# Audio tower: the inverse roots of three channel norms travel by DMA instead of by TensorE

### Which function is being tuned?

```
def _cnorm(x, g, b):
    m = jnp.mean(x, axis=1, keepdims=True)
    v = jnp.var(x, axis=1, keepdims=True, ddof=1)
    return (x - m) * jax.lax.rsqrt(v + EPS) * g[None, :, None] + b[None, :, None]

h = relu(_cnorm(_conv(x, conv0_w, conv0_b, 5, 3), n0_w, n0_b))
h = relu(_cnorm(_conv(h, conv1_w, conv1_b, 4, 2), n1_w, n1_b))
h = relu(_cnorm(_conv(h, conv2_w, conv2_b, 2, 1), n2_w, n2_b))
h = relu(_cnorm(_conv(h, conv3_w, conv3_b, 2, 1), n3_w, n3_b))
f = jnp.transpose(h, (0, 2, 1))
```

### What does the change do?

- `bcast`, the three bf16 parts (four VectorE operations a round) and the selecting matrices with their set-up are gone. SyncE stores the 8 rows of `rs` in DRAM (two DMAs) once the root is made, and reads each of the seven rows that are needed back, repeated over 128 partitions (256 KB each), into a ring of `NWIDE = 3` SBUF tiles `RB`; a slot is filled again once its tile is normalised.
- The two PSUM banks of `RB` go to conv0, which now has four banks instead of two.
- `variances` moves from behind conv1 of the round's first clip to its ninth matmul. The four reciprocals move from clip 2's low parts to clip 1's; the root moves from ahead of clip 3's ReLUs into clip 2's.
- SyncE's program is cut by rounds. The order of normalising and splitting changes, and so do the places of the preparation for the next 16 clips; `inverse` and the second split of the weights are cut into pieces that stand between low parts.

```
+NWIDE = 3
-    P0, V, RB = bank[0:2], bank[4], bank[5:7]
+    roots_of = nc.dram_tensor("roots", (2 * GS, T1), F32, kind="Internal").ap()
+    P0, V = bank[0:2] + bank[5:7], bank[4]
...
     def sync(sp):
...
+        def roots_stored(g):
+            sp.wait_ge(rs_done, g)
+            for turn in range(2):
+                sp.dma_start(roots_of[turn * GS:(turn + 1) * GS, :], rs[turn:P:VROWS, :]).then_inc(roots_out, 16)
+
+        def wide(g, n, tile):
+            at = norms_before(g) + n
+            group, turn = lane_of(tile)
+            if n == 0:
+                sp.wait_ge(roots_out, 32 * g)
+            until(sp, n_done, at - NWIDE + 1)
+            src = bass.AP(roots_of.tensor, roots_of.offset + (turn * GS + group) * T1, [(0, P), (1, T1)])
+            sp.dma_start(RB[:, at % NWIDE, :], src).then_inc(wide_in[at % NWIDE], 16)
...
+            rows(0)
+            if has(g, "batch"):
+                roots_stored(g)
+            wides(0, 3)
+            rows(1)
+            if g % SET_GROUPS == SET_GROUPS - 1 and set_at(g) + 1 < NSETS:
+                load_x(set_at(g) + 1)
+            rows(2)
+            wides(3, 5)
+            rows(3)
+            wides(5, 7)
+            rows(4)
...
     def scalar(act, ahead_steps):
...
+        def batch_roots(g):
+            act.wait_ge(iv_done, g * 4)
+            until(act, n_done, norms_before(g))
+            nc.scalar.activation(rs[:, :], iv[:, :], ACT.Sqrt).then_inc(rs_done, 1)
...
-                for t in range(2):
+                for t in range(3):
                     for r in range(4):
                         relu0(g * 4 + (t + 1), (t + 1) % 2, r)
-                        if r == 1 and step_at(g, t):
+                        if r == 1 and t == 1 and has(g, "batch"):
+                            batch_roots(g)
...
-            if has(g, "batch"):
-                act.wait_ge(iv_done, g * 4)
-                until(act, parts_done, g * 4 - 6)
-                nc.scalar.activation(rs[:, :], iv[:, :], ACT.Sqrt).then_inc(rs_done, 1)
...
     def vector(dve, ahead_steps):
...
-            dve.wait_ge(spread, at + 1)
+            dve.wait_ge(wide_in[at % NWIDE], 16 * (at // NWIDE + 1))
...
-            nc.vector.tensor_tensor(N[:, slot, :], RB[norms_par(g, par, n)][:, :], sums_of(1 - par, tile), ALU.mult)\
+            nc.vector.tensor_tensor(N[:, slot, :], RB[:, at % NWIDE, :], sums_of(1 - par, tile), ALU.mult)\
...
+            elif batch:
+                between = inverse_variances(g)
...
                 for r in range(4):
                     low0(g * 4 + 1, 1, r)
...
+                    if r >= 1:
+                        pull(between, 1)
+            pull(between, 5)
...
-            if batch:
-                dve.wait_ge(rs_done, g)
-                nc.vector.tensor_copy(mt[:, :], rs[:, :]).then_inc(parts_done, 1)
-                dve.wait_ge(parts_done, g * 4 - 3)
-                nc.vector.scalar_tensor_tensor(rr[:, :], mt[:, :], minus[:, 0:1], rs[:, :], ALU.mult, ALU.add)\
-                    .then_inc(parts_done, 1)
...
-                nc.vector.tensor_copy(mt[:, :], rr[:, :]).then_inc(parts_done, 1)
...
-                nc.vector.scalar_tensor_tensor(RS[:, :], mt[:, :], minus[:, 1:2], rr[:, :], ALU.mult, ALU.add)\
-                    .then_inc(parts_done, 1)
...
-            for n in range(9):
-                if n < len(norms):
-                    normalise(g, par, n, norms[n])
-                if 0 <= n - 2 < len(norms):
-                    split(g, par, n - 2, norms[n - 2])
-                if n >= 5 and conv1:
+            for n in range(8):
+                for part in NORM_ORDER[n]:
+                    if part < len(norms):
+                        normalise(g, par, part, norms[part])
+                for part in SPLIT_ORDER[n]:
+                    if part < len(norms):
+                        split(g, par, part, norms[part])
+                if n in (1, 4) and step_at(g, 2 + n // 4):
+                    quadratic(step_at(g, 2 + n // 4))
+                if n >= 4 and conv1:
...
     def tensor(pe, ahead_steps):
...
-            until(pe, h0_low, at - 1)
+            until(pe, h0_low, at - 3)
...
-            until(pe, n_done, norms_before(g) + (n - 1))
-            nc.tensor.matmul(RB[norms_par(g, par, n)][:, :], selB[:, row_of(tile), :], RS[:, :], start=True, stop=True).then_inc(spread, 1)
...
+                if s == 0 and has(g, "batch"):
+                    f[8] = lambda: variances(g - 1, 1 - par)
...
-            if has(g, "batch"):
+            if g >= NG:
                 variances(g - 1, 1 - par)
...
             elif g == NG:
-                for pieces in (0, 1, 1, 1, 1):
-                    spread_next()
-                    pull(ahead_steps, pieces)
-                conv3(g, {4: spread_next, 8: spread_next})
+                pull(ahead_steps, 4)
+                conv3(g, {})
...
+NORM_ORDER = ((0, 1), (), (2, 3), (4,), (5,), (6,), (), ())
+SPLIT_ORDER = ((0,), (1,), (2,), (3,), (4,), (5,), (6,), ())
```

More of the change, by code:

```diff
@@ L134, in tiles_of @@
     return tiles(g) if isinstance(g, int) else full
-BASE = (("F", [P, B * T3], F32), ("cols", [P, NCOLS], F32), ("ident", [P, P], F32), ("minus", [P, 2], F32),
+BASE = (("F", [P, B * T3], F32), ("cols", [P, NCOLS], F32), ("ident", [P, P], F32),
         ("bc", [P, 3], F32))
@@ L141 @@
 CONV_FIRST = (("wc23", [P, 2, 8, P], F32R), ("W0", [P, P], F32R), ("selV", [P, 2, VROWS], F32),
-              ("selB", [P, NTILE, P], BF16), ("RS", [P, T1], BF16), ("vs", [P, T1], F32), ("iv", [P, T1], F32),
-              ("rs", [P, T1], F32), ("rr", [P, T1], F32), ("mt", [P, T1], BF16))
+              ("vs", [P, T1], F32), ("iv", [P, T1], F32), ("rs", [P, T1], F32), ("RB", [P, NWIDE, T1], F32))
 BOTH_SECOND = (("A0", [P, 2, 2, 4, T1 + 2], F32R), ("Y1", [P, 2, GS, T1], F32), ("Fp0", [P, 2, DM], F32R),
@@ L152 @@
             ("onesC", [P, P], F32), ("w0", [RROWS, 2, P], F32), ("w0k", [RROWS, 4], F32), ("w0m", [RROWS, 2], F32),
-            ("w0t", [RROWS, 2, P], F32), ("w0p", [RROWS, P], F32R), ("part0", [RROWS, 3], F32),
-            ("rows_of", [P, NTILE], F32))
+            ("w0t", [RROWS, 2, P], F32), ("w0p", [RROWS, P], F32R), ("part0", [RROWS, 3], F32))
 TAPS = (("wraw", [P, 16, P], F32), ("wmean", [P, 16], F32))
@@ L339, in __init__ @@
         self.rs_done = sem("rs_done")
-        self.parts_done = sem("parts_done")
-        self.spread = sem("spread")
+        self.roots_out = sem("roots_out")
+        self.wide_in = [sem(f"wide_in{i}") for i in range(NWIDE)]
         self.n_done = sem("n_done")
@@ L395, in convolutions @@
 def convolutions(nc, a, sb, s, bank):
-    F, cols, ident, minus, bc, W1, wc1, R, wc23 = sb["F"], sb["cols"], sb["ident"], sb["minus"], sb["bc"], sb["W1"], sb["wc1"], sb["R"], sb["wc23"]
-    W0, selV, selB, RS, vs, iv, rs, rr, mt, A0 = sb["W0"], sb["selV"], sb["selB"], sb["RS"], sb["vs"], sb["iv"], sb["rs"], sb["rr"], sb["mt"], sb["A0"]
+    F, cols, ident, bc, W1, wc1, R, wc23 = sb["F"], sb["cols"], sb["ident"], sb["bc"], sb["W1"], sb["wc1"], sb["R"], sb["wc23"]
+    W0, selV, RB, vs, iv, rs, A0 = sb["W0"], sb["selV"], sb["RB"], sb["vs"], sb["iv"], sb["rs"], sb["A0"]
     Y1, sq1, A1, A2, N, AF, Y23, sq23, xs, XT0 = sb["Y1"], sb["sq1"], sb["A1"], sb["A2"], sb["N"], sb["AF"], sb["Y23"], sb["sq23"], sb["xs"], sb["XT0"]
@@ L401, in convolutions @@
     ps, S, wraw, wmean, w0, w0k, w0m, w0t, w0p = sb["ps"], sb["S"], sb["wraw"], sb["wmean"], sb["w0"], sb["w0k"], sb["w0m"], sb["w0t"], sb["w0p"]
-    part0, rows_of, S0 = sb["part0"], sb["rows_of"], sb["S0"]
+    part0, S0 = sb["part0"], sb["S0"]
     x_in, c0_in, w_in, const_in, ones_set, tg_clear = s.x_in, s.c0_in, s.w_in, s.const_in, s.ones_set, s.tg_clear
@@ L409, in convolutions @@
     conv3_done, y_done, var_done, vs_done, iv_done = s.conv3_done, s.y_done, s.var_done, s.vs_done, s.iv_done
-    rs_done, parts_done, spread, n_done, relu_done = s.rs_done, s.parts_done, s.spread, s.n_done, s.relu_done
+    rs_done, roots_out, wide_in, n_done, relu_done = s.rs_done, s.roots_out, s.wide_in, s.n_done, s.relu_done
     ah_done, al_done, a_pads = s.ah_done, s.al_done, s.a_pads
@@ L472, in sync @@
         sp.dma_start(wraw[:, :, :], a["wconv"]).then_inc(w_in, 16)
[L473 to L482, removed]
@@ L483, in sync, with store @@
-        for dst, name in ((raw1, "mlp1"), (raw2, "mlp2")):
-            sp.dma_start(dst, a[name]).then_inc(mlp_in, 16)
+        def store(m):
+            group, k = divmod(m, NTAP)
+            sp.wait_ge(low_ready, m + 1)
+            rows = scratch[k:2 * NTAP:NTAP, group * SET * T0:(group + 1) * SET * T0]
+            sp.dma_start(rows.rearrange("i (p t) -> p i t", p=P), row_slot(m).bitcast(F32)).then_inc(row_out(m), 16)
+        def roots_stored(g):
+            sp.wait_ge(rs_done, g)
+            for turn in range(2):
+                sp.dma_start(roots_of[turn * GS:(turn + 1) * GS, :], rs[turn:P:VROWS, :]).then_inc(roots_out, 16)
@@ new lines, in wide, with step, rows, wides @@
+        def wide(g, n, tile):
```

(185 more changed lines are left out.)

### What did one profiled run look like?

The page is one execution under the profiler, slowest core; times in us unless marked ns, Lnnn a source line. Parts: engine busy times, 40 slices in busy tenths (PEclk is TensorE's granted clock), DMA queues, the critical chain, the costliest instruction groups (busy, mean ns, idle before and its releaser), DMA issues.

```text
span 1134.9 us, 16264 instructions
## 1 busy us (share of the span) xinstructions
PE 1053.2 (93%) x5178; PEld 790.2 (70%) x5178; DVE 772.3 (68%) x1724; ACT 621.4 (55%) x1163; POOL 306.5 (27%) x764
## 2 busy tenths in 40 slices
PE   4298899999999999989999998999999999889998
PEld 3176666777766777767777775657777777678886
DVE  5756686686886687777668668764533647499983
ACT  2235555665665565675566566555344434467665
POOL 1511223121233211323222111000400503177841
PEclk9599999999999999999999999999999999999998
DMA  2511123101113101114111100002000000123222
GB/s 65 154 29 29 29 75 103 25 20 39 39 57 108 29 21 29 48 51 128 30 29 29 30 20 1 1 1 99 1 1 1 1 1 2 29 63 81 77 73 60
DMA packets 46787, 48.44 MB, mean 43 GB/s; under 512 B 14859, under 2 KB 43566, under 8 KB 44206
## 3 DMA queue, kind: packets, MB, share of 16 engines
q1 hardware_dynamic: 41058, 29.97, 8.8%
q0 software_dynamic: 5120, 17.31, 6.1%
q10 hardware_dynamic: 524, 0.12, 0.1%
HBM read 25.15 MB, written 13.63 MB: 34 GB/s over the span
## 4 chain that ended last, share of the span: by engine, by line
PE 74%; DVE 11%; ACT 6%; issue 4%; POOL 3%; DMA 1%; SPq 1%; ACTq 0%; DVEq 0%; POOLq 0%
PE bank L995 26%; PE bank L1420 18%; PE bank L1020 11%; PE bank L977 5%; PE bank L1045 3%; DVE A L799 2%; PE bank L1056 2%; PE bank L1872 2%; PE bank L962 2%; ACT A L595 1%; PE bank L1433 1%; DVE st L1656 1%; ACT sq L608 1%; POOL S L496 1%; DVE rr L881 1%
## 5 line engine op out<-in xcount | busy, mean ns | idle before, releaser
L995 PE MATMUL bank<-A,wc 128*128 128x512 f32 x1536 | 429.2, 411 | 0.0
L995 PEld LDWEIGHTS bank<-A,wc 128*128 128x128 f32 x1536 | 291.0, 191 | 70.4 <-ACT sq L608 6.7
L799 DVE SCALAR_TENSOR_TENSOR A<-bank,A 128x512 fp32r<-128x512 f32 x256 | 171.2, 682 | 128.9 <-ACT A L595 128.3
L595 ACT ACTIVATE A<-bank 128x512 fp32r<-128x512 f32 x256 | 149.0, 599 | 120.0 <-PE bank L977 116.1
L1420 PE MATMUL bank<-A,R 128*128 128x512 f32 x768 | 185.8, 395 | 3.1 <-ACT Y L1334 2.6
L1420 PEld LDWEIGHTS bank<-A,R 128*128 128x128 f32 x768 | 143.7, 188 | 40.3 <-ACT Y L1334 4.7
L1020 PE MATMUL bank<-A,wc 128*128 128x512 f32 x576 | 154.3, 407 | 3.6 <-DVE A L830 2.5
L977 PE MATMUL bank<-R,W 128*128 128x512 f32 x256 | 108.0, 425 | 42.4 <-DMA R<-scratch 24.2
L606 ACT ACTIVATE Y<-bank,bc 128x512 f32<-128x512 f32 x112 | 76.7, 685 | 118.6 <-PE bank L995 85.1
L1020 PEld LDWEIGHTS bank<-A,wc 128*128 128x128 f32 x576 | 108.6, 189 | 28.6 <-DVE A L830 3.4
L508 POOL DMA_DIRECT2D R<-scratch x64 | 34.2, 534 | 282.4 <-PE bank L977 278.0
(11 more groups left out here) (160 smaller groups left out, 1381.1 us busy)
## 6 DMA issues: line engine op xcount, KB each, us to landing
scratch<-S SPq DMA_DIRECT2D x44, 256.0 KB, 2.2
R<-scratch POOLq DMA_DIRECT2D x64, 176.0 KB, 3.3
GW<-wx SPq DMA_DIRECT2D x64, 129.0 KB, 2.2
R<-scratch POOLq DMA_DIRECT2D x64, 88.0 KB, 3.7
xs<-in_xpad SPq DMA_DIRECT2D x4, 642.5 KB, 5.7
wx<-in_wr SPq DMA_DIRECT2D x1, 2064.0 KB
out<-O SPq DMA_DIRECT2D x16, 128.0 KB, 2.0
wraw<-in_wconv SPq DMA_DIRECT2D x1, 1024.0 KB, 5.0
```

Of the source, the lines that this page charges most:

```text
L595: nc.scalar.activation(A0[:, slot, 0, r, 1:T1 + 1], P0[r % 2][:, :], ACT.Relu).then_inc(h0_high, 1)
L799: nc.vector.scalar_tensor_tensor(A0[:, slot, 1, r, 1:T1 + 1], P0[r % 2][:, :], 0.0, A0[:, slot, 0, r, 1:T1 + 1].bitcast(F32), ALU.max, ALU ...
L995: mm = nc.tensor.matmul(conv_bank(g, s)[:, :], wc1[:, w, tap, :], A0[:, s % 2, x, r, o:o + T1], start=(n == 0), stop=(n == 23))
```

### How fast was the old version?

| | |
|---|---|
| time, median of 3 runs (range) | 1140.04 us (1136.68 to 1142.19) |
| the profiled execution: its time, its span | 1136.72 us, 1134.9 us |
| granted TensorE clock, mean | 0.976 of full speed |
| TensorE matmul busy | 1053.2 us, 93% |
| VectorE, ScalarE, GpSimd busy | 772.3, 621.4, 306.5 us |
| chain of work that ended last, by engine | PE 74%, DVE 11%, ACT 6%, issue 4%, POOL 3% |
| TensorE busy in 236 to 280 us and in 280 to 324 us | 43.90 and 41.33 of 44 us |
| VectorE busy in the same two stretches | 33.69 and 34.55 of 44 us |
| DMA share of the same two stretches | 0.11 and 0.18 |
| TensorE busy from 60 to 764 us | 677.8 of 704 us |

### What happened to the run time?

New time over old: 0.9934, so faster.

| | before | after |
|---|---|---|
| time, median | 1139.84 us (7 runs, 1136.68 to 1142.32) | 1132.26 us (7 runs, 1130.44 to 1133.28) |
| ratio | | 0.9934 (95% interval 0.9915 to 0.9952) |
| span of the profiled execution | 1134.9 us | 1131.3 us |
| TensorE matmul busy; mean granted clock | 1053.2 us; 0.976 | 1025.9 us; 0.969 |
| HBM read | 25.15 MB | 54.51 MB |

The account below looks back on a forecast made before the run. TensorE was taken to bound the kernel where the change acts (busy 677.8 of 704 us from 60 to 764 us). 1140 - 26 (matmuls) - 10 (waits) + 6 (draining rounds) = 1110 us, range 1096 to 1129 us.

Parts of the forecast that it names:

- 112 spreading matmuls at 0.23 us, 26 us: TensorE's stream: 112 spreading matmuls are removed, each taking 0.23 us of the stream, so 26 us are saved.
- 10 of the 17.1 us of waits for low parts come back: conv0: four banks instead of two and the root a clip earlier return 10 of 17.1 us of waits.
- The draining rounds cost 6 us: Three draining rounds: only the MLP pieces hide the DRAM round trip; 2 us a round charged, 6 us in all.
- in full rounds the root is ready a clip before its first use, so this hides: Full rounds: the root is ready about a clip (8 us) before first use, hiding the DRAM trip of about 7 us.
- 7 us forecast: Round trip through DRAM: store plus a smaller load (3.7 us to land), about 7 us, against some 2.5 for the parts.
- My slower case, 1168 us: SyncE: refills queue behind row stores, normalising starves, conv2 waits 3 us in 16 rounds, 48 us; chance of slower 0.07.

### Why was the prediction wrong?

The forecast was 1110 us (1096 to 1129); 1132.26 us was measured. The direction was right (0.66% faster), the size was not: 7.6 us against 30.

- **The main cause of the measured outcome.** The change frees TensorE of 112 matmuls (26 us) and of nearly all waits for low parts, the rest that VectorE takes of each conv0 tile (15 us). About 30 us of it were lost in three stops of 7.4 us (22.0 us in all) and the low clock behind them (0.77 of full over 11.2 us in the one measured, 2.6 us each). In them GpSimd waited up to 9.8 us for the last rows of the next 16 clips' inputs, ahead of copies of border columns (pads) that conv1 needed, because SyncE's queue had a root, its landing and three broadcasts ahead of the stores of these rows. With the row stores alone moved ahead of the root's trip, TensorE's waits for pads fell from 22.0 to 1.6 us and the kernel took 1113.69 us, inside the range of the forecast. That this lies so near 1110 us is in part luck: the waits gave back more than was forecast, and two kinds of new wait had no term at all (both below).
- **"112 spreading matmuls at 0.23 us, 26 us": held.** In the two rounds that prepare nothing for a next set, seven of them went and the round fell from 38.9 to 37.3 us, 1.6 = 7 x 0.23 us.
- **"10 of the 17.1 us of waits for low parts come back": too small, and priced apart from the rest.** conv0 no longer waits for a bank at all; conv1 waits 1.8 us for low parts, so 15.3 us came back. In round 0 another 2.2 us of waiting for the variances went, as the second split of the weights no longer stood in one piece ahead of them. The clock rose to 1.00 in three stretches of 44 us that had shown 0.96 (60, 456 and 676 us), about 5 us. With conv0 back on two banks, in a kernel that also has the pads ahead of GpSimd's load and the transposes later, the time was 1144.4 instead of 1111.23 us: the banks are worth 33 us under the new order, an estimated 14 of them through the lower clock (mean 0.963 against 0.975). 25.7 of its 33.7 us of waits for low parts stand where VectorE runs norms and splits between them; of the 12 waits before, one did.
- **"The draining rounds cost 6 us": too dear by 2.5 us.** In each of the three rounds that drain the pipe VectorE waited 6.1 to 6.4 us for a broadcast, 19.6 us in all with a shorter wait, but TensorE had MLP pieces to run. From round 14's second clip to the end it was 501.8 us before and 499.5 us after; without 25 matmuls (5.8 us) that leaves a cost of 3.5 us.
- **The step that failed: "in full rounds the root is ready a clip before its first use, so this hides".** The trip from the root through DRAM did hide for the norms: no full round of the changed kernel shows VectorE waiting for a broadcast, and the trip was sized about right (2.2 us from the root's store to the first broadcast's issue and 3.5 us to its landing in round 7, against 7 us forecast). What I left out is who else uses SyncE's queue and who waits for that: the sum had nothing for it, and the runs show about 30 us. I named row stores as something that delays the refills; it was the other way round, the refills delayed the row stores, and these are waited for by an engine with other work behind the wait. My slower case, 1168 us, had refills queue behind the stores and starve the normalising; in the changed kernel that did not happen. A little of it showed once the stops were gone: with the row stores first, VectorE waited 3.6 us for broadcasts in each of two rounds.
- **Two terms missing from the sum.** The transposes for the next set's norm wait 1.74 us in five rounds, 8.7 us, for a variance piece that now stands behind the first two norms. Put eight matmuls later they no longer wait, but in four of the rounds conv2 and conv3 then waited instead, and only 0.3 to 0.4 us of each came back; the time fell by 6.4 us in all. conv2 and conv3 also wait 6.4 us in rounds 2 to 13 for VectorE's split, where they had not waited before; no run tried what that is worth, and its cause is open.

In numbers, the profiled executions: TensorE busy 27.3 us less. It waits 22.0 us more for pads, 9.5 for the split ahead of conv2 and conv3 (2.5 to 12.0, the drain included), 8.7 at the transposes and 1.7 for ScalarE's squares, and 15.3 less for low parts and 2.2 less in round 0: 24.4 us more by these waits, against 23.7 us of standing still and a span 3.6 us shorter. Written as the forecast was, 1140 - 26 (matmuls) - 15 (low parts) - 2 (round 0) - 5 (clock) + 3.5 (drain) + 30 (stops) + 8.7 (transposes) + 6.4 (conv2, conv3) = 1141 us, against 1132.3 us measured. This sum adds waits as if each came whole to the end; the transposes' case, 8.7 us of waits and 6.4 us of time, shows that they need not.

### What carries over to other kernels?

When data moves from a matmul to a DMA round trip, list everything that shares the issuing engine's program, and ask for each what waits behind it: a queue worked off in order that waits for a late value delays all that stands after it, and the delay travels through whichever engine waits next. Put stores that another engine waits for ahead of a trip that has slack, and in the waiting engine put work that is ready ahead of the wait; the first gave 18.6 us here, the second 14.7 us, and neither touched the arithmetic. Freed PSUM banks can be worth more than the matmuls that freed them (33 against 26 us here, under an order that leans on them), but only an experiment with the order kept and the banks taken away shows it.

### What did the runs show of the hardware?

**Row stores behind broadcasts land late.** In round 7 the three row stores landed 4.9 to 5.2 us after issue behind three broadcasts of 256 KB, 6.9 to 7.2 us in the kernel with the pads ahead of the load, which has the same broadcasts ahead, and 2.4 to 2.5 us with none ahead. The Trainium skill, "DMA: Bandwidth & Descriptors", section "Queues, rings and completion order", says that SyncE owns one row of rings and that each DMA engine takes a ring's descriptors in order; the late landings (5.0 against 2.4 us) fit that. What part is the ring's order and what part the load of the DMA engines (0.92 busy in the stop) no run here tells apart.

**VectorE slowed GpSimd's small copies once its second input came from SBUF.** L530, now L572, copies border columns for conv2 and conv3; the mean of its 64 copies of 128x2 went from 207 to 361 ns. The kernel before, timeline (the normalising reads PSUM and SBUF), and then the kernel after (both inputs in SBUF, and lower down a low part that reads PSUM and SBUF):

```profile
328.41 0.68 DVE L809 TENSOR_TENSOR N<-bank,Y 128x512 f32<-128x512 f32 x1
328.62 0.19 POOL L530 CAST A<-A 128x4 fp32r<-128x4 f32 x1 [2.00 <-DVE A L830]
```

```profile
322.05 0.69 DVE L848 TENSOR_TENSOR N<-RB,Y 128x512 f32<-128x512 f32 x1
...
322.26 0.52 POOL L572 CAST A<-A 128x2 fp32r<-128x2 f32 x1 [1.56 <-DVE A L869]
...
325.38 0.69 DVE L838 SCALAR_TENSOR_TENSOR A<-bank,A 128x512 fp32r<-128x512 f32 x1
...
325.59 0.19 POOL L572 CAST A<-A 128x2 fp32r<-128x2 f32 x1 [0.81 <-DVE A L869]
```

Beside the normalising out of SBUF the copy ends only with VectorE's instruction (322.78 against 322.74), and takes 0.52 us instead of 0.19. The Trainium skill, "SBUF — State Buffer", section "Who interferes with whom", states that a VectorE instruction with two SBUF inputs contends with a GpSimd instruction that reads SBUF; the trace agrees (0.52 against 0.19 us). No wait of TensorE is put down to these copies here.

**The clock stays low after a stop.** Across the stop of 7.4 us in round 7 the mean granted clock was 0.66, and over the 11.2 us behind it, with TensorE busy 11.18 us of them, 0.77; in the 16.3 us before it 1.00. That is 2.6 us of work lost behind the stop, about a third of what it lasted.
